# An audio tower on one core: the set-up program merged into the main program, and heads of 62 and 64 table rows

## The edit

The first program and the barrier are gone. The loads are issued inside the main program: those of the convolution and the batch norm first on SyncE's queue, then clip 0's x, then the rest; the key rows, keys and query and key weights on ScalarE's queue. Each group has its own semaphore, awaited at its first use in clip 0. The Gram products follow clip 0's convolution, the reordering of weights follows its `spread_out`, the bias products its token values. The -1 rows and the maximum rows move from rows 48, 49 of each head to rows 62, 63; the tables are filled with zeros at the start, and `score` contracts 62 rows and `attend` 64 (zeros in rows 48 to 61).

```diff
+MAX_ROW = HW - 2
-        with nc.Block() as block:        # the set-up program, all of it
...
-        nc.all_engine_barrier(sems_to_clear=range(setup_full.num, pool_chain.num + 1))
@@ sync @@
+                load(bn_root, "bn_var", conv_in)
+                load(conv_w, "conv_w", conv_in)
+                load_rows(hf[0][:, 0, :], inp["conv_rows"][1:2, :], conv_in)
+                load_rows(hf[0][:, 1, :], inp["conv_rows"][2:3, :], conv_in)
+                load_rows(nf[:, 0, :], inp["conv_rows"][3:4, :], conv_in)
+                load_rows(conv_b[:, :], inp["conv_rows"][0:1, :], conv_in)
+                def weights():
...
+                    sp.wait_ge(const_ready, 4)
+                    sp.wait_ge(tables_zero, 2)
+                    for i in range(TABLES):
+                        for j in range(2):
+                            sp.dma_start(kT[i][HW * j + MAX_ROW:HW * (j + 1), :, :].bitcast(F32),
+                                         maxT[16 * j:16 * j + 16, :]).then_inc(minus_rows, 16)
                 def x_load(c):
...
+                    if c == 0:
+                        weights()
@@ tensor @@
+                pe.wait_ge(start_ready, 2)
+                for k in range(DK):
+                    last = pe.matmul(prob_bank[0][:, k * 128:(k + 1) * 128], ones[:, 0:1].broadcast_to([128, 128]),
+                                     bn_diagonal[:, k, :], start=True, stop=True)
+                last.then_inc(bn_full, 1)
+                def key_products():
+                    pe.wait_ge(key_rows_in, 16)
+                    for j in range(DK):
+                        for k in range(NK):
+                            last = pe.matmul(score_bank[0][:, j * D:(j + 1) * D], key_rows[:, k, j * 128:(j + 1) * 128],
+                                             key_rows[:, k, :], start=k == 0, stop=k == NK - 1)
+                    last.then_inc(gram_full, 1)
                 def conv(c, tt):
...
+                        if c == 0:
+                            pe.wait_ge(conv_in, 16 * 6)
...
+                        if c == 0:
+                            key_products()
                 def token_values(c, tt, half):
...
+                        if c == 0:
+                            bias_products()
                 def score(c, st, h):
...
-                                         qT[i][r:r + CORE, p, tt * TT:(tt + 1) * TT],
-                                         kT[i][r:r + CORE, p, :], start=True, stop=True)
+                                         qT[i][r:r + MAX_ROW, p, tt * TT:(tt + 1) * TT],
+                                         kT[i][r:r + MAX_ROW, p, :], start=True, stop=True)
                 def attend(c, st, h):
...
-                                         kT[i][r:r + CORE + 2, p, tt * TT:(tt + 1) * TT],
-                                         qT[i][r:r + CORE + 2, p, :], start=True, stop=True)
+                                         kT[i][r:r + HW, p, tt * TT:(tt + 1) * TT],
+                                         qT[i][r:r + HW, p, :], start=True, stop=True)
@@ scalar @@
+                act.dma_start(key_rows, inp["key_rows"][:, :, :]).then_inc(key_rows_in, 16)
+                act.dma_start(keys[:, :, :], inp["keys"][:, :, :]).then_inc(keys_in, 16)
+                for st in range(SETS):
+                    act.dma_start(heads_w[st], inp["qkv_w"][:, st, :, 0:2 * D]).then_inc(heads_in, 16)
@@ vector @@
+                for i in range(TABLES):
+                    last = dve.memset(kT[i][:, :, :].bitcast(F32), 0.0)
+                last.then_inc(tables_zero, 1)
...
+                    if c == 0 and i == 1:
+                        dve.wait_ge(gram_full, 1)
+                        dve.tensor_copy(gram[:, :, :], score_bank[0][:, :].rearrange("p (j d) -> p j d", j=DK))\
+                           .then_inc(gram_copied, 1)
@@ gpsimd @@
+                pool.wait_ge(conv_in, 16 * 6)
+                link(pool.tensor_scalar(bn_root[:, :], bn_root[:, :], EPS, None, ALU.add))
+                pool.tensor_tensor(bn_root[:, :], bn_root[:, :], neg_half[:, :], ALU.pow).then_inc(bn_root_ready, 1)
+                for i in range(TABLES):
+                    last = pool.memset(qT[i][:, :, :].bitcast(F32), 0.0)
+                last.then_inc(tables_zero, 1)
```

More of the change, by code:

```diff
@@ L161 @@
 MX_N = {key: n for n, key in enumerate(MX_RUN)}
-LOADS = 12 + 4 + 1 + 8
 def audio_tower(nc, inp, out):
@@ L273, in audio_tower @@
         prob_bank = [psum("prob0"), psum("prob1")]
-        loaded = sem("loaded")
-        const_ready = sem("const_ready")
-        setup_full = sem("setup_full")
-        setup_done = sem("setup_done")
+        conv_in = sem("conv_in")
+        key_rows_in = sem("key_rows_in")
+        keys_in = sem("keys_in")
+        token_in = sem("token_in")
+        heads_in = sem("heads_in")
+        mix_in = sem("mix_in")
+        out_in = sem("out_in")
+        const_ready = sem("const_ready")
+        tables_zero = sem("tables_zero")
+        minus_rows = sem("minus_rows")
+        start_ready = sem("start_ready")
+        bn_root_ready = sem("bn_root_ready")
+        bn_full = sem("bn_full")
+        gram_full = sem("gram_full")
+        gram_copied = sem("gram_copied")
+        arranged = sem("arranged")
+        bias_full = sem("bias_full")
+        bias_ready = sem("bias_ready")
         bank_full = ([sem("front_full0"), sem("front_full1")], [sem("back_full0"), sem("back_full1")])
@@ L352, in audio_tower @@
         bn_diagonal = room[:, NK * D:NK * D + D].rearrange("p (k d) -> p k d", k=DK)
-        with nc.Block() as block:
[L355 to L457, removed]
@@ L469, in _, with load, load_rows @@
             def _(sp):
+                def load(dst, name, semaphore):
+                    full = (slice(None),) * len(INPUTS[name])
+                    sp.dma_start(dst[full], inp[name][full]).then_inc(semaphore, 16)
+                def load_rows(dst, src, semaphore):
+                    sp.dma_start(dst, src[0, :].partition_broadcast(dst.shape[0])).then_inc(semaphore, 16)
+                load(bn_root, "bn_var", conv_in)
[5 more added lines that the diff above has]
+                def weights():
+                    load(values, "values", token_in)
+                    load(route, "route", token_in)
+                    load(routed, "routed", token_in)
+                    load(wo, "wo", out_in)
+                    load(bv, "bv", out_in)
+                    sp.dma_start(bias_in, inp["qk_bias"][:, :]).then_inc(out_in, 16)
+                    for m in range(2):
+                        load_rows(bo[:, m, :], inp["bo"][m:m + 1, :], out_in)
+                    sp.dma_start(qkv_w[:, :, :, 2 * D:3 * D], inp["qkv_w"][:, :, :, 2 * D:3 * D]).then_inc(mix_in, 16)
+                    load(ln_cols, "ln_cols", mix_in)
+                    load(mix_rw, "mix_rw", mix_in)
+                    load(ex_rw, "ex_rw", mix_in)
+                    load_rows(mix_rb[:, :], inp["mix_rb"][0:1, :], mix_in)
+                    load_rows(ex_rb[:, :], inp["ex_rb"][0:1, :], mix_in)
+                    sp.wait_ge(const_ready, 4)
[4 more added lines that the diff above has]
+                                         maxT[16 * j:16 * j + 16, :]).then_inc(minus_rows, 16)
                 def x_load(c):
@@ L496, in place_max @@
                     for j in range(2):
-                        row = HW * j + CORE
+                        row = HW * j + MAX_ROW
                         sp.dma_start(qT[i][row:row + 2, :, :].bitcast(F32),
@@ L533, in done, with bias_products @@
                     ins.then_inc(FILL[c, name][1], 1)
+                pe.wait_ge(start_ready, 2)
[10 more added lines that the diff above has]
+                    last.then_inc(gram_full, 1)
+                def bias_products():
+                    pe.wait_ge(out_in, 16 * 5)
+                    for m in range(2):
+                        for k in range(DK):
+                            last = pe.matmul(score_bank[1][:, m * D:(m + 1) * D], bv[:, m, k:k + 1].broadcast_to([128, 128]),
+                                             wo[:, m, k, :], start=k == 0, stop=k == DK - 1)
+                    last.then_inc(bias_full, 1)
+                    pe.wait_ge(arranged, 1)
+                    for x in range(4):
+                        last = pe.transpose(prob_bank[1][:, 2 * x:2 * x + 2], bias_heads[:, x * 128:(x + 1) * 128],
+                                            ident[0:2, 0:2])
+                    last.then_inc(bias_full, 1)
                 def turn(c, name, src):
@@ L583, in gram_ @@
                     wait_read(pe, c, "n1T")
+                    if c == 0:
+                        pe.wait_ge(gram_copied, 1)
                     ps = take(c, "gz")
@@ L601, in keys_ @@
                         wait_read(pe, c, "sp")
+                        if c == 0:
+                            pe.wait_ge(keys_in, 16)
                     ps = take(c, f"a{pair}")
@@ L614, in token_values @@
                         wait_read(pe, c, f"a{2 * half + 1}")
```

(68 more changed lines are left out.)

## The program it belongs to

```python
for clip in range(32):                       # x: [32, 256, 128]; each clip gives 252 rows of 256
    h = batch_norm(relu(conv(x, 5 taps) + b))
    a = layernorm(h) @ keys.T                # 1024 keys
    h = h + gelu(a / norm(a) * sqrt(1024)) @ values      # norm(a) from the Gram matrix of the keys
    h = h + 2 * top2_gated_lora(layernorm(h))
    h = h + attention_16_heads(layernorm(h))             # set 0
    x = h + sum(p[m] * (attention_16_heads_m(n) @ wo[m] + bo[m]) for m in (0, 1))  # sets 1 and 2
    out[clip] = x + top2_of_8_experts(layernorm(x))
```

## Baseline

| what | before |
|---|---|
| median of three runs | 3526.49 us (3521.16 to 3534.02) |
| profiled execution, its own time | 3545.24 us |
| span of the profile | 3543.5 us |
| mean granted TensorE clock | 0.969 |
| busy: PE, DVE, ACT, POOL | 3337.5, 2167.8, 1567.6, 241.7 us |
| granted clock in 0 to 40, 40 to 80, 80 to 120, 120 to 160, 160 to 200 us | 1.00, 0.79, 0.68, 0.68, 0.87 |
| granted clock in 3000 to 3400, 3400 to 3543.5 us | 0.97, 0.72 |
| first x load issued | 40.41 us |

### Its profile

How to read it: one execution, slowest core, us unless ns; L and a number is a source line. 1 busy time by engine, 2 the same in 40 slices (tenths; PEclk the granted TensorE clock), 3 DMA queues, 4 the chain that set the end, 5 groups by cost and what they waited for, 6 DMA issues and landing times. The chain is left out here.

```text
span 3543.5 us, 62248 instructions
## 1 busy us (share of the span) xinstructions
PE 3337.5 (94%) x22896; PEld 2467.5 (70%) x22896; DVE 2167.8 (61%) x5467; ACT 1567.6 (44%) x3268; POOL 241.7 (7%) x459
## 2 busy tenths in 40 slices
PE   4689999999999999999999999999999999999987
PEld 3567777767777776777776777777677777667754
DVE  2366666676665666666667666666766656666552
ACT  0244445544444544444554444455444445444343
POOL 0000000000000000000000000000000000000000
PEclk8799999999999999999999999999999999999986
DMA  2123433333442332333333334233233333334330
GB/s 91 28 48 83 82 69 66 73 65 59 82 82 65 70 67 49 83 82 68 67 73 65 59 82 83 65 69 71 56 72 82 76 65 67 64 60 81 76 68 28
DMA packets 209859, 243.09 MB, mean 69 GB/s; under 512 B 23234, under 2 KB 191766, under 8 KB 209176
## 3 DMA queue, kind: packets, MB, share of 16 engines
q1 hardware_dynamic: 209560, 239.12, 33.1%
HBM read 78.94 MB, written 8.26 MB: 25 GB/s over the span
## 5 line engine op out<-in xcount | busy, mean ns | idle before, releaser
L1105 DVE TENSOR_REDUCE row_max<-score 126x2 f32<-126x504 f32 x1536 | 985.9, 677 | 214.4 <-PE score L687 202.9
L896 ACT ACTIVATE room<-prob 126x504 f32<-126x504 f32 x1536 | 830.5, 593 | 401.9 <-PE prob L711 389.3
L687 PE MATMUL score<-kT,qT 48*126 48x252 f32 x3072 | 523.2, 325 | 71.4 <-DMA qT<-q_lo 38.0
L711 PE MATMUL prob<-qT,kT 50*126 50x252 f32 x3072 | 521.0, 324 | 23.7 <-ACT room L896 17.4
L687 PEld LDWEIGHTS score<-kT,qT 48*126 48x126 f32 x3072 | 335.8, 189 | 257.3 <-issue 112.3
L711 PEld LDWEIGHTS prob<-qT,kT 50*126 50x126 f32 x3072 | 342.2, 188 | 214.8 <-ACT room L896 146.5
L785 PE MATMUL front<-experts,hidT 128*126 128x256 f32 x1024 | 247.6, 390 | 0.0
L726 PE MATMUL back<-room,vaug 126*32 126x252 f32 x3584 | 245.7, 394 | 0.9 <-ACT room L896 0.9
L616 PE MATMUL front<-values,gelT 128*126 128x256 f32 x1024 | 236.4, 379 | 0.0
L1227 POOL TENSOR_SCALAR var<-mv 126x2 f32<-126x2 f32 x192 | 41.9, 218 | 2624.9 <-DVE mv L945 2624.9
L785 PEld LDWEIGHTS front<-experts,hidT 128*126 128x126 f32 x1024 | 186.1, 189 | 36.0
(11 more groups left out here) (173 smaller groups left out, 4989.2 us busy)
## 6 DMA issues: line engine op xcount, KB each, us to landing
experts<-in_fw SPq DMA_DIRECT2D x128, 512.0 KB, 5.0
kT<-k_hi SPq DMA_DIRECT2D x384, 126.0 KB, 3.7
qT<-q_hi SPq DMA_DIRECT2D x384, 126.0 KB, 4.0
kT<-k_lo SPq DMA_DIRECT2D x192, 126.0 KB, 3.8
qT<-q_lo SPq DMA_DIRECT2D x192, 126.0 KB, 4.2
out<-hf SPq DMA_DIRECT2D x32, 252.0 KB
xs<-in_x SPq DMA_DIRECT2D x32, 128.0 KB, 2.2
qT<-maxT SPq DMA_DIRECT2D x192, 15.8 KB
```

The costliest lines, as they stand in the source:

```text
L687: last = pe.matmul(score_bank[n % 2][0:TT, tt * TP:(tt + 1) * TP], qT[i][r:r + CORE, p, tt * TT:(tt + 1) * TT], kT[i][r:r + CORE, p, :], s ...
L711: last = pe.matmul(prob_bank[n % 2][0:TT, tt * TP:(tt + 1) * TP], kT[i][r:r + CORE + 2, p, tt * TT:(tt + 1) * TT], qT[i][r:r + CORE + 2, p ...
L896: act.activation(probs[:, n % RING, :, :], prob_bank[n % 2][0:TT, 0:2 * TP].rearrange("p (k t) -> p k t", k=2), ACT.Exp, scale=SCALE[st]). ...
L1105: dve.tensor_reduce(row_max[SET_N[c, st] % 2][:, :, h], score_bank[n % 2][0:TT, 0:2 * TP] .rearrange("p (t k) -> p t k", t=2), AX.X, ALU.m ...
```

## On the chip

Faster: a run takes 0.84% less time than it did.

The changed kernel takes 3500.23 us, the median of four runs (3499.6 to 3505.18), beside 3526.61 us for the kernel before: 26.4 us less, ratio 0.9916 with an interval of 0.9893 to 0.9939. Run again later on another chip it took 3502.01 us beside 3531.66 us, ratio 0.9926 (0.9912 to 0.9940).

A forecast was written before the change was run, and what follows sets the result against it. The set-up, conversion and clip 0 chain was taken to bound the first 55 us, and busy TensorE the steady stretch. Starting 30 us earlier, less 6 us for Gram products, nets 24 us: 3526 - 24 = 3502 us, between 3489 and 3514.

The forecast's parts named there:

- A start that comes earlier shifts the whole run: Steady stretch: TensorE is busy for 1169.79 of 1200 us, so an earlier start should shift the rest of the run with it.
- The convolution starts 30 us earlier, at 14 us: Clip 0's start: first loads land at 10 to 12 us, convolution starts at about 14 instead of 43.78 us, 30 us earlier.
- The Gram products between the convolution and the first rows cost 6 us: Clip 0: Gram products of 10.02 us and a 0.7 us copy replace a 4.5 us gap before normalised rows, 6 us more.
- Net 24 us from the start: Start of the run: the earlier convolution less what the Gram products give back saves 24 us, 3526 to 3502 us.
- 62 and 64 rows cost the same as 48 and 50: Heads' products: 170 ns each with 48 and 50 rows, same 252 columns streamed, so 62 and 64 rows cost the same.
- The way to the other side, more rows cost time in the products or in the clock: Heads' products: 5% on 1044 us costs 52 us, run ends at 3554 us; chance of slower 0.04.
- start term: Clip 0's start: convolution 30 us earlier, 6 us given back to the Gram products, net 24 us saved.

## Looking back

### Why the prediction was right, and which of its steps were off

The changed kernel takes 3500.2 us against 3526.6, and 3502 was forecast. Two causes make the gain, and the forecast had only one of them, sized too large. The main one is the earlier start: clip 0's convolution begins at 24.9 instead of 43.8 us, and the merged program alone, with the old heads of 48 and 50 rows, took 3512.0 us beside 3527.2, 15.2 us less. The second is the granted clock of TensorE: the heads of 62 and 64 rows alone, with the old set-up program, took 3522.5 us, 4.8 us less, and about 9 us less on top of the merged program (mean granted clock 0.9782 against 0.9757).

- *A start that comes earlier shifts the whole run.* Right. TensorE is busy for 97% of the steady stretch (1200 to 2400 us) before and after, and the lead of 18.9 us at clip 0 is still 18.8 at clip 2, after the stretch in which clip 0 fills the pipeline.
- *The convolution starts 30 us earlier, at 14 us.* It started at 24.9 us, 18.9 us earlier: the term was too large by 11 us, for two reasons that runs took apart. The first group of loads was put at 10 to 12 us and landed at 16.4 us, since ScalarE's 3.5 MB share the transfer engines with it; with those loads issued only after it, it landed at 8.5 us, the convolution began at 17.0 us and the kernel took 3492.5 us. The Trainium skill, "DMA: Bandwidth & Descriptors", section "Issuing engines are not separate DMA queues", says that transfers started by different engines run on the same 16 DMA engines and interleave; these landings agree. Then the two diagonals on VectorE, 0.48 us before, took 5.27 us beside GpSimd's zero fill of 5.21 us; with the fill behind them they took 0.48 us again, and the convolution began 4.0 us earlier. The Trainium skill, "SBUF — State Buffer", section "SBUF: two separate sides", calls the port pair that VectorE and GpSimd share an exclusive lock, which the first to start keeps for a whole instruction. The trace agrees that one engine shuts the other out, but here the hold outlasted one instruction: the fill is three memsets of 1.78 us, and both diagonals ended only behind the last.
- *The Gram products between the convolution and the first rows cost 6 us.* They cost 1.1 us: from the start of the convolution to that of the product with the Gram matrix it was 56.88 - 43.78 = 13.1 us before and is 39.14 - 24.91 = 14.2 us now. They ran in 7.07 us, right behind the convolution, not 10.02 (why is not shown: the granted clock reads 1.00 in both stretches), and the normalised rows (35.66 us) do not wait for them: batch norm and statistics run beside them. Only the transposes behind them on TensorE wait, until 37.87 us.
- *Net 24 us from the start.* It was 17.7 us by the lead at the product with the Gram matrix, and 15.2 us by the run with the merged program alone (11 to 23 by its interval).
- *62 and 64 rows cost the same as 48 and 50.* Right for one product (169 and 168 ns against 170), but the step looked at the clock only as a danger, and the gain lay there. The steady stretch read "1.00" in a window of 1200 us, and that figure is rounded: the profile before has ten short falls to 1.2 GHz between 320 and 3200 us, each right behind a wait of TensorE for a table, and at each the changed kernel's lead grows by 1.5 to 3.6 us. The added rows take most of them away: in two profiles with 48 and 50 rows 15 of 50 such waits (0.5 us or longer) were followed by a fall, in five with 62 and 64 rows 6 of 125. Over 12 runs with the rows alone the mean granted clock was 0.9766 against 0.9743 over 18 runs without, and the 18 runs of the kernel before show what that is worth: 3517.55 us at 0.978 and 3539.49 at 0.970, 2.7 us for 0.001. 0.0023 times that is 6 us, and the mean times differ by 5.8 us (3527.6 and 3521.8). So, for the rows alone, the clock carries the whole effect within the noise.
- *The way to the other side, more rows cost time in the products or in the clock.* No run shows any of it: the products took 169 and 168 ns, and the clock rose.

So the total came out within 2 us by luck: a start term 6 to 9 us too large met a clock term of 5 to 9 us that was missing.

What stays open: by what mechanism the rows keep the clock up; why the rows in the shifted products alone, with the scores at 48, already gave the full effect (3503.1 us, clock 0.9787); and how the gain depends on the number of rows, as no count between 50 and 64 was tried for the shifted products (`attend`). The added rows 48 to 61 hold zeros. But wherever `attend` contracts 64 rows, the maximum and -1 rows also lie at 62 and 63 instead of 48 and 49, and no run parts the two: one with those two rows left in place and zeros contracted behind them would.

### What to carry to other kernels

A granted clock of "1.00" over a long window can hide short falls: compare the starts of one instruction for each round in two traces, and where the lead jumps, look at the clock in windows of 1 us. When set-up is merged into the first round, issue what the first product needs alone and let the rest follow its landing (8 us here), and keep long GpSimd fills away from the short VectorE operations that the chain waits for (4 us here). Where an operand's table has spare zero rows, contracting them too cost no time in a product and went with fewer falls of the clock here (5 to 9 us of 3527); try it, and take the mean over some ten runs, as executions of the kernel before alone spread over 22 us.

### What the runs showed of the hardware that was not expected

- TensorE's clock fell from 2.4 to 1.2 GHz in the midst of a stretch with TensorE 97% busy, after a single wait of 0.58 to 1.39 us, when two large groups of products contracted 48 and 50 rows (15 falls behind 50 waits of 0.5 us or longer). With 62 and 64 rows it once stayed at 2.4 GHz after a wait of 1.65 us, and fell behind 6 of 125 such waits, after 0.73 to 1.27 us.
- With 14 more rows that hold zeros, and the maximum and -1 rows moved behind them, the mean clock rose from 0.9743 (18 runs) to 0.9766 (12 runs).
- Two VectorE operations of 128 x 128 took 5.27 us beside a GpSimd fill and 0.48 us without it.
- The first group of loads (1.1 MB) landed at 16.4 us with 3.5 MB on another engine's queue beside it, and at 8.5 us without.
